# Audio tower block on one core: residuals of the fill on ScalarE, high weights together, fourth tokens behind the first values

**Profiler page.** The page is one execution under the profiler, slowest core; times in us unless marked ns, Lnnn a source line. Parts: engine busy times, 40 slices in busy tenths (PEclk is TensorE's granted clock), DMA queues, the critical chain, the costliest instruction groups (busy, mean ns, idle before and its releaser), DMA issues. The chain is left out here.

```text
span 100.7 us, 2072 instructions
## 1 busy us (share of the span) xinstructions
PE 88.3 (88%) x656; PEld 79.8 (79%) x656; DVE 82.6 (82%) x282; ACT 63.3 (63%) x148; POOL 52.6 (52%) x62
## 2 busy tenths in 40 slices
PE   5894996486899999999999999899989999949970
PEld 2583893485899999999999999799979985518850
DVE  5699889559869889879879979778999888699950
ACT  3725879076149399579939938967754213897640
POOL 1597583034408966993894895794609336000000
PEclk9999999999999999999999999999999999999999
DMA  1970000014004102300500200300000000000695
GB/s 44 345 252 0 0 0 3 0 35 122 0 0 88 61 3 57 99 0 0 150 3 0 67 18 0 70 5 7 0 0 0 7 0 3 0 0 7 187 252 153
DMA packets 6476, 5.13 MB, mean 51 GB/s; under 512 B 833, under 2 KB 6337, under 8 KB 6466
## 3 DMA queue, kind: packets, MB, share of 16 engines
q1 hardware_dynamic: 6048, 4.81, 17.4%
q10 hardware_dynamic: 418, 0.20, 0.8%
HBM read 2.37 MB, written 1.51 MB: 38 GB/s over the span
## 5 line engine op out<-in xcount | busy, mean ns | idle before, releaser
L535 PE MATMUL bank<-kern,vv 92*128 92x92 f32 x128 | 15.7, 274 | 1.6 <-DVE xnTl L1118 1.2
L818 POOL TENSOR_TENSOR pcos<-base,con 128x368 f32<-128x368 f32 x8 | 7.8, 974 | 17.0 <-ACT base L636 17.0
L535 PEld LDWEIGHTS bank<-kern,vv 92*128 92x128 f32 x128 | 15.0, 192 | 2.0 <-DVE xnTl L1118 1.3
L846 POOL TENSOR_SCALAR yn<-h,mv,rr 128x128 f32<-128x128 f32 x18 | 14.2, 798 | 1.0 <-POOL rr L836 1.0
L636 ACT ACTIVATE uT<-bank 128x368 f32<-128x368 f32 x14 | 6.4, 475 | 10.2 <-PE bank L339 10.1
L836 POOL TENSOR_TENSOR rr<-powin,expo 128x3 f32<-128x3 f32 x8 | 7.2, 899 | 6.9 <-DVE powin L1022 6.9
L450 PE MATMUL bank<-wtok,xT 128*128 128x128 f32 x48 | 8.4, 319 | 2.5 <-DVE wuvl L920 2.1
L863 POOL TENSOR_TENSOR rr<-powin,expo 128x6 f32<-128x6 f32 x7 | 9.3, 1335 | 2.2 <-DVE powin L1112 2.2
L567 PE MATMUL bank<-wo,prod 128*128 128x128 f32 x84 | 10.5, 275 | 0.0
L450 PEld LDWEIGHTS bank<-wtok,xT 128*128 128x128 f32 x48 | 7.2, 224 | 4.1 <-DVE wuvl L920 2.4
L972 DVE SCALAR_TENSOR_TENSOR prod<-bank,uT 128x368 f32<-128x368 f32 x16 | 8.5, 536 | 2.4 <-PE bank L535 1.9
(11 more groups left out here) (155 smaller groups left out, 239.1 us busy)
## 6 DMA issues: line engine op xcount, KB each, us to landing
xT<-patches SPq DMA_DIRECT2D x8, 184.0 KB, 3.0
bswp<-base SPq DMA_DIRECT2D x12, 92.0 KB, 2.2
out<-h SPq DMA_DIRECT2D x7, 128.0 KB, 1.9
wuv<-uv_t SPq DMA_DIRECT2D x1, 320.0 KB, 3.2
out<-h SPq DMA_DIRECT2D x1, 224.0 KB, 2.7
out<-h SPq DMA_DIRECT2D x2, 112.0 KB, 2.4
con<-consts SPq DMA_DIRECT2D x1, 156.0 KB, 3.5
wo<-o_t SPq DMA_DIRECT2D x1, 128.0 KB, 3.1
```

Of the source, the lines that this page charges most:

```text
L535: last = mm(per_batch(kv_ps[c], b), vv[g.par][:, b, c * 128:(c + 1) * 128], per_batch(kern[g.par], b), start=True, stop=True)
L846: last = nc.gpsimd.tensor_scalar(yn[g.par][:, j, :], h2[:, (g.n * NT + j) * D:(g.n * NT + j + 1) * D], mv2[g.par][:, j, 0:1], rr2[g.par][: ...
```

**Starting point.**

- time, median of 3: 102.56 us (102.41 to 103.06)
- profiled execution: 102.51 us, span 100.7 us
- busy share of the span: PE, PEld: 88%, 79%
- busy share: DVE, ACT, POOL: 82%, 63%, 52%
- granted TensorE clock: full in all slices

**Reference program.**

```python
h = patches @ W + b                          # (32, 92, 128): 92 patches of 128 numbers for each sequence
x = layernorm(h)                             # attention works on this
xn = x / max(norm(x) * 128 ** -0.5, eps) * ln_g
u, v, base = split(silu(xn @ uv_w.T + uv_b)) # 256, 256 and 128 columns
q, k = rope(base * gamma + beta)
kern = square(relu((q @ k.T + toeplitz(w_bias)) / sqrt(128)))
h = h + x + (u * (kern @ v)) @ o_w.T + o_b   # "h + x" is the residual
y = layernorm(h)
h = h + fp8(y, scale from max|y|) @ fp8(weight.T)
```

**Change tried.** ScalarE writes the second and third high weights in the same step (-2), ahead of the first group's values; before, the third came a step later, behind those values. The residuals of groups 1 and 2, which VectorE wrote in place (`early_residual`), go to ScalarE (`kept_residual`, both at the end of step 0), and that of group 0 moves behind the first swapped base. On VectorE the second group is normalised ahead of the second low weights, and the third low weights come ahead of the rotations. TensorE puts the first swapped base into another bank, makes the fourth group's tokens behind the first values in step -1 rather than in step 0 ahead of the second base, and takes scores ahead of the swapped base for the last group. GpSimd makes cosines and sines of the first group ahead of the third powers. For the last group, VectorE and ScalarE handle the scores of the group before it ahead of the statistics and the swapped base.

```diff
--- before.py
+++ after.py
...
@@ -248,6 +248,10 @@
 
             return tok_ps[0] if g.last() else kv_ps[0]
 
+        def swapped_bank(g):
+
+            return kv_ps[1] if g.first() else scores_bank(g)
+
         def out_bank(j):
 
             return (ring[0], tok_ps[0], tok_ps[3])[j]
@@ -457,6 +461,8 @@
 
             def transpose_tokens(g):
                 if g.there():
+                    if g.n == 1:
+                        pe.wait_ge(swp_silu, 1)
                     wait(pe, xn_ready, g.n + 1)
                     wait(pe, yT_ready, g.n - 3)
                     for j, t0 in enumerate(TILE):
@@ -465,27 +471,23 @@
 
             def step(k):
                 g = k + 1
-                if k.n != 0:
-                    base_product(g)
+                base_product(g)
+                if g.last():
+                    scores(k)
                 if g.first() or g.last():
 
 
                     if g.first():
                         pe.wait_ge(wswp_ready, 1)
-                        pe.wait_ge(wuvl_ready, 2)
                     else:
                         pe.wait_ge(wswp_ready, 2)
                         pe.wait_ge(h2_ready, G - 3)
-                    split_product(scores_bank(g)[:, 0:T], (wswp[:, 0, :], wswp[:, 1, :]),
+                    split_product(swapped_bank(g)[:, 0:T], (wswp[:, 0, :], wswp[:, 1, :]),
                                   (xnTh[g.par][:, :], xnTl[g.par][:, :]), True, True).then_inc(swp_ready, 1)
-                if k.n != 0 and not k.last():
+                if not k.last() and not g.last():
                     scores(k)
-                if k.n != -1:
+                if k.n > 0 or k.n < -1:
                     tokens(k + 3)
-                if k.n == 0:
-                    base_product(k + 1)
-                if k.n == 0:
-                    scores(k)
                 g = k + 1
                 if g.there():
 
@@ -507,6 +509,8 @@
                             last = split_product(ps[0:S, b2 * E:(b2 + 1) * E], x, [part[:, E:2 * E] for part in weights(g)],
                                                  b2 == 0 and not g.first(), b2 == 1)
                         last.then_inc(ring_ready, 1)
+                if k.n == -1:
+                    tokens(k + 4)
                 g = k + 2
                 if g.first():
                     tokens(g + 2)
@@ -648,13 +652,21 @@
             act.wait_ge(rawl_ready, 1)
             swap_weights((rawh, rawl))
 
+            def positive_part(g):
+
+                wait(act, sum_ready, g.n + 1)
+                run(positive[:, :], ssum[:, :], ACT.Relu).then_inc(relu_ready, 1)
+
+            def square(g):
+
+                wait(act, relu_ready, g.n + 1)
+                run(kern[g.par][:, :], positive[:, :], ACT.Square).then_inc(kern_ready, 1)
+
             def scores_squared(g):
 
                 if g.there():
-                    wait(act, sum_ready, g.n + 1)
-                    run(positive[:, :], ssum[:, :], ACT.Relu).then_inc(relu_ready, 1)
-                    wait(act, relu_ready, g.n + 1)
-                    run(kern[g.par][:, :], positive[:, :], ACT.Square).then_inc(kern_ready, 1)
+                    positive_part(g)
+                    square(g)
 
             def residual_home(g, j):
 
@@ -662,11 +674,11 @@
 
             def kept_residual(g):
 
-                if g.there() and g.n not in (1, 2):
+                if g.there():
 
                     wait(act, resid_ready, g.n + 1)
-                    if g.n == 3:
-                        act.wait_ge(res_ready, 3)
+                    if g.n == 1:
+                        act.wait_ge(xn_ready, 2)
                     for j in range(NT):
                         last = run(residual_home(g, j), tokens_bank(g)[:, j * D:(j + 1) * D],
                                    ACT.Identity, scale=ra1[g.par][:, j:j + 1], bias=nm1[g.par][:, j:j + 1])
@@ -696,10 +708,15 @@
                         act.wait_ge(col_in, 16)
                     wait(act, p_ready, g.n - 1)
                     silu(g, 0, base[g.par][:, :], ring[g.c % 2][:, 0:T], **own_bias(g, C_BBASE))
+                if g.last():
+                    positive_part(k)
                 if g.first() or g.last():
                     act.wait_ge(swp_ready, 1 if g.first() else 2)
-                    run(bswp[g.par][:, :], scores_bank(g)[:, 0:T], ACT.Silu, **own_bias(g, C_BBASES)).then_inc(swp_silu, 1)
+                    run(bswp[g.par][:, :], swapped_bank(g)[:, 0:T], ACT.Silu, **own_bias(g, C_BBASES)).then_inc(swp_silu, 1)
+                if g.first():
+                    kept_residual(g)
                 if g.last():
+                    square(k)
                     transposed_output(k + -2)
                 g = k + 2
                 if g.there() and g.n != 1:
@@ -713,7 +730,7 @@
                         last = run(xn[g.par][:, j, :], tokens_bank(g)[:, j * D:(j + 1) * D], ACT.Identity,
                                    scale=gain[:, j:j + 1], bias=offset[:, j:j + 1])
                     last.then_inc(xn_ready, 1)
-                if not k.last():
+                if not k.last() and not (k + 1).last():
                     scores_squared(k)
                 g = k + 2
                 if g.there() and not g.first():
@@ -732,7 +749,6 @@
                     high_part(g)
                 if k.n == -2:
                     high_weights(1)
-                if k.n == -1:
                     high_weights(2)
                 g = k + 1
                 if g.last():
@@ -743,7 +759,10 @@
                         silu(g, 3 + c, uT[g.par][:, c, :], ring[(g.c + 3 + c) % 2][:, 0:T], **own_bias(g, C_BU0 + c))
                 if k.n in (2, 3):
                     magnitudes(k + -2)
-                kept_residual(k + 2)
+                if k.n == 0:
+                    kept_residual(k + 1)
+                if k.n >= 0:
+                    kept_residual(k + 2)
                 g = k + -1
                 if k.last():
 
@@ -863,8 +882,6 @@
                         nc.gpsimd.tensor_tensor(rr1[g.par][:, :], powin1[g.par][:, :], expo[:, :], ALU.pow).then_inc(pow1_ready, 1)
 
             def step(k):
-                if k.n == -1:
-                    first_powers(k + 3)
                 cosines(k + 1)
                 if (k + 1).last():
                     sines(k + 1)
@@ -881,8 +898,7 @@
                     pool.wait_ge(yt_ready, g.n - 1)
                     nc.gpsimd.tensor_scalar(yn[g.par][:, 0, :], h2[:, g.n * NT * D:(g.n * NT + 1) * D],
                                             mv2[g.par][:, 0, 0:1], rr2[g.par][:, 0:1], ALU.subtract, ALU.mult).then_inc(yn_part_ready, 1)
-                if k.n != -1:
-                    first_powers(k + 3)
+                first_powers(k + 3)
 
             steps(pool, step)
 
@@ -1077,18 +1093,9 @@
                     v.scalar_tensor_tensor(nmrx[:, :], mv1[0][:, :, 0], -1.0, rxg[:, :], ALU.mult, ALU.mult).then_inc(scale_ready, 1)
                 elif g.there():
                     wait(dve, pow1_ready, g.n + 1)
+                    wait(dve, res_ready, g.n - 1)
                     offsets(g, 2).then_inc(scale_ready, 1)
                     residual_gain(g)
-
-            def early_residual(g):
-
-                dve.wait_ge(resid_ready, g.n + 1)
-                wait(dve, res_ready, g.n)
-                dve.wait_ge(xn_ready, g.n + 1)
-                for j in range(NT):
-                    last = v.tensor_scalar(tokens_bank(g)[:, j * D:(j + 1) * D], tokens_bank(g)[:, j * D:(j + 1) * D],
-                                           ra1[g.par][:, j:j + 1], nm1[g.par][:, j:j + 1], ALU.mult, ALU.add)
-                last.then_inc(res_ready, 1)
 
             def first_statistics(g):
                 if g.there():
@@ -1146,24 +1153,26 @@
                 low_bits(g)
 
                 gains(g + 1)
+                normalised(g + 1)
                 low_weights(1)
                 first_means(g + 2)
                 first_variances(g + 2)
-                normalised(g + 1)
-                early_residual(g + 1)
+                low_weights(2)
                 rotate(g, 0)
                 rotate(g, 1)
-                gains(g + 2)
                 low_bits(g + 1)
                 rotate_rest(g)
-                low_weights(2)
+                gains(g + 2)
 
             def step(k):
                 join(k + -1)
                 if k.n > 0:
                     gains(k + 2)
+                if (k + 1).last():
+                    scores_with_bias(k)
                 second_statistics(k + -1)
-                scores_with_bias(k)
+                if not (k + 1).last():
+                    scores_with_bias(k)
                 if (k + 1).last():
 
                     rotate(k + 1, 0)
@@ -1176,8 +1185,6 @@
                 second_means(k + -1)
                 second_variances(k + -1)
                 first_statistics(k + 3)
-                if k.n == 0:
-                    early_residual(k + 2)
                 rotate(k + 1, 0)
                 first_means(k + 3)
```

**Predicted.** TensorE was taken to bound the repeating steps, so idle time regained in the fill is kept whole. Gains of 2.1, about 1.0 and some 0.2 us made 3.3 us less: 99.3 us, range 98.4 to 101.0.

**Outcome.** The kernel now needs 2.5% less time.

The changed kernel took 100.17 us (99.98 to 100.21, 4 runs) against 102.81 (102.41 to 104.15, 4 runs): the ratio is 0.9752, 95% interval 0.9709 to 0.9795, faster. The profiled execution took 100.15 us with a span of 98.3 us, 2.4 us under the span of before. Some executions are slower (the 104.15 above; two profiles of the experiments had a granted clock of 0.50, TensorE's 1.2 GHz level, for some 3 us before 16 us and took about 1.5 us longer), so every ratio is of the fast runs alone, for before 102.41 to 103.06, and sizes are read from stretches of the trace behind that place.

The account below looks back on a forecast made before the run.

Parts of the forecast that it names:

- The main cause: In the fill, TensorE's wait for the third low weights before the fourth group's tokens goes: 2.1 us back.
- The residuals' term: In the fill, residuals 1 and 2 leave VectorE: about 1.0 of 1.2 us waited for group 2's low half back.
- ScalarE takes them at no cost: In the fill, ScalarE pays about 1.13 us per residual, but most of that falls into its idle time.
- The last group's term: At the last group, the scores come sooner: some 0.2 us back.
- The way to no gain: ScalarE becomes the fill's path: three residuals cost 3.4 us against 3.1 regained, time 102.9; chance of within 1%: 0.06.
- the two fill terms: In the fill, 2.1 us from the third low weights and about 1.0 from the residuals, 3.1 regained.

**Why the prediction was right, and where its sum was off.**

The forecast was 99.3 us, 3.3 less than before, with a range of 98.4 to 101.0: TensorE bounds the repeating steps, so idle time that it regains in the fill is kept in full. The sum was 2.1 us for the wait on the third low weights, 1.0 for the residuals and 0.2 at the last group. The time was 100.17, inside the range, and the kernel is faster by 2.5%. Below, the first base is that of group 0, and step k runs from TensorE's base product of group k+1 to that of group k+2.

**The main cause holds and is shown.** The fourth group's tokens no longer stand ahead of the second base, waiting 2.1 us for low weights that came last in VectorE's list. With the third high and low weights made earlier and the tokens moved behind the first values, and nothing else, TensorE reaches the second base 2.26 us sooner relative to the first; in the whole change it is 2.41. The forecast counted 2.1. The remaining 0.15 us (the normalising of group 1, GpSimd's order and the residuals) was not taken apart. That this reaches the time is shown too: by itself this order left the time at 0.9761 of before, the whole change at 0.9752, and the steps behind the fill kept their length.

**The residuals' term holds in its place.** The forecast counted 1.0 us from taking them off VectorE, by way of the 1.2 us that the first attention product waited for the low half of group 2. Moved alone they shorten step 0 by 1.40 us; in the whole change step 0 is 1.32 shorter. The order of weights alone left step 0 as it was (8.83 against 8.84 us), so this gain is the residuals' own.

**That ScalarE takes them at no cost does not hold.** The forecast put their cost into ScalarE's idle time, read from busy shares of whole windows, and charged nothing. But the two stand directly ahead of the third base's SiLU. The step between that base and the next grew from 8.22 to 8.69 us, and by as much (8.68) when the residuals were moved alone. With one of the two a step later it was 8.22 again, and the step behind it grew instead, from 8.46 (in a kernel with the same fill as the changed one) to 8.95. The timeline of the changed kernel shows the chain: the base's product ends at 25.84, the SiLU starts only at 26.46, and the normalised tokens of group 3, which ScalarE writes behind it, are complete at 28.02, so that TensorE's transposition of them starts at 28.07. About half of the loss, 0.24 us, has arisen when it is done. The other half, 0.23 us, comes in the attention product (2.16 us against 1.92 before): the low half of group 3, which its second half needs, starts at 29.61, after that product has begun:

```profile
25.51 0.33 PE L343 MATMUL bank<-xnTl,wuvh 128*128 128x368 f32 x1
...
26.46 0.51 ACT L640 ACTIVATE base<-bank 128x368 f32<-128x368 f32 x1
...
26.82 1.20 ACT L730 ACTIVATE xn<-bank,nm,rr 128x128 f32<-128x128 f32 x3
...
27.05 0.99 POOL L837 TENSOR_TENSOR pcos<-base,con 128x368 f32<-128x368 f32 x1 [2.02 <-ACT base L640]
...
27.41 0.65 DVE L1038 TENSOR_SCALAR powin<-mv 128x3 f32<-128x3 f32 x1
...
28.07 0.55 PE L469 MATMUL bank<-con,xn 128*128 128x128 f32 x3
...
29.17 2.16 PE L539 MATMUL bank<-kern,vv 92*128 92x92 f32 x16
...
29.61 0.53 DVE L1125 SCALAR_TENSOR_TENSOR xnTl<-bank,xnTh 128x368 fp32r<-128x368 f32 x1
```

The low half is late by way of GpSimd: its cosines wait for that SiLU, run beside one small VectorE instruction and hold it to 0.65 us. This is the late SiLU again: the same instruction took 0.64 us when the residuals were moved alone, but 0.17 before and with one of the two a step later.

Step 2 lost 0.25 us in the changed kernel's profile (8.73 us against 8.48), but not by the residuals, since the kernel with the last group's order put back has the same fill and took 8.46. The trace shows where it arose. The third of GpSimd's products for the output of group 0 took 1.21 us beside a VectorE rotation, where all 18 of that kind took 0.79 to 0.80 in the execution of that other kernel; the sines came later by as much, and VectorE's rotation waited 0.94 us for them rather than 0.49:

```profile
30.74 1.21 POOL L865 TENSOR_SCALAR yn<-h,mv,rr 128x128 f32<-128x128 f32 x1
...
32.92 0.60 DVE L1004 SCALAR_TENSOR_TENSOR qT<-psin,col,qT 128x368 f32<-128x368 f32 x1 [0.94 <-POOL psin L846]
```

With that VectorE fell behind, and the low half of group 4 came 4.33 us after the base of group 3 rather than 4.01. In that other kernel's execution the rotation lost instead (0.79 us rather than 0.59). Why the two met differently with the same code stays open.

**The last group's term had the wrong sign.** The forecast gave 0.2 us for scores that come sooner there. They do, and TensorE's wait for the squared scores went from 0.46 to 0.16 us. But VectorE's statistics of group 5 lie behind the last rotation, and with them GpSimd's normalised output and the join of group 6. The rotation now waits for sines whose SiLU was put behind the Relu. Putting the order back brought those statistics 0.39 us forward, from 5.90 to 5.51 us after the last base.

Together: 2.41 us up to the second base and 1.32 in step 0 regained; 0.47 in step 1, 0.25 in step 2 and 0.53 behind the base of group 7 given back; the first base starts 0.06 later: 2.42 us, against 2.4 between the spans. Of the 0.53, 0.39 is the last group's, and 0.14 lies behind the start of VectorE's last copy, in the last store. The misses partly cancel: the two fill terms came out 0.63 us larger than their 3.1, while 1.25 us were given back where the forecast had counted a gain of 0.2. So the time lies nearer to the forecast than the separate terms do. The way to no gain that the forecast named, ScalarE as the path of the fill, is real but small: 0.47 us of a feared 3.4, since it holds one base only and the residual of group 0 cost nothing that the trace shows.

**What to carry to other kernels.**

When an engine waits on an item that is late only because of where it stands in another engine's list, moving that item is worth the whole wait if the waiting engine is full from there on (here 2.26 us for a wait of 2.1). Work moved to an engine with idle time costs what it delays the next thing in that list, if that starts a chain: here two residuals of 2.17 us made one SiLU 0.52 us later and a step 0.47 us longer, and one residual alone cost that step nothing. Look at what stands behind the work in order, not at the window's busy share. Ahead of the end, put first what the last chain needs, here the swapped SiLU and the sines, even where another engine then waits a little for scores.

**What the hardware showed.**

In these traces VectorE and GpSimd hold each other up for whole instructions. In step 1 of the changed kernel an addition on 128x3 numbers on VectorE took 0.65 us rather than its usual 0.17 and ended at 28.06, as GpSimd's cosines ended at 28.04. In the last group the one that comes second pays: with its order put back the sines start at 70.51 and the rotation at 70.66, and the sines take 0.99 us and the rotation 1.24; in the changed kernel two rotations start at 69.49 and 70.00 and take 0.58 and 0.59 us, and the sines, started at 69.97 while the first still runs, take 1.45. The Trainium skill, "SBUF — State Buffer", section "Who interferes with whom", states that the two engines share a pair of ports, that the instruction that issues first holds it to its end, that a VectorE instruction with two SBUF inputs contends with a GpSimd instruction that reads SBUF, and that tensor_scalar can contend. The first two places agree. The third agrees only in part: the sines took 0.46 us more than with the order put back, while the first rotation ended 0.10 us after they had started, so they also lost to the second, which started 0.03 us after them.
